# Writing out the steps of two looped stages in a graph-network kernel

## The chip, the core and the metric

The kernel runs on one core of one Trainium2 chip. The metric is the device time of one execution in microseconds (us). Three runs of the kernel before gave 3642.63, 3643.23 and 3644.43 us; their median is 3643.23 us.

## The reference

Two graph layers run over 50000 nodes of 160 channels (64 scalars, 32 vectors of three components) and 25000 edges, in float32. What the stages around the change compute is:

```python
def _eq_ln(x, w0, b0, w1):              # layer norm of scalars, rms norm of vectors
    s, v = _split(x)
    s = s - s.mean(axis=1, keepdims=True)
    s = s * rsqrt(square(s).mean(axis=1, keepdims=True) + EPS) * w0 + b0
    v = v * rsqrt(square(v).mean(axis=(1, 2), keepdims=True) + EPS) * w1[None, :, None]
# node stage: h = relu(layer norm of x), x1 = x + h, and the normed h for layer 0
# edge and scatter stages of two layers: gather, products, softmax, segment sums
# feed-forward stage, per node (a0 is one number per node):
s2, v2 = _eq_ln(x, ln2_w0, ln2_b0, ln2_w1)
fs, fv = _eq_lin(s2, v2, f1_ws, f1_bs, f1_wv)
fs, fv = fs * a0, fv * a0[:, :, None]
sc = silu(fs[:, :M0])
fv = fv * sigmoid(fs[:, M0:])[:, :, None]
os_, ov = _eq_lin(sc, fv, f2_ws, f2_bs, f2_wv)
return x + _merge(os_ * a0, ov * a0[:, :, None])
```

## The kernel before

The program is hand-ordered: every engine has its own instruction stream, and the streams meet at semaphores. Six stages follow each other: `prepare`, `nodes`, then for each of two layers `edges`, `softmax` and `scatter`, and at the end `feed`. Nodes are padded to 50176 rows.

`nodes` (L345) works on 28 groups of 128 x 14 rows. A step k of every engine does its share of a software pipeline: SP loads group k + 3, stores x1 of group k and the table g of group k - 1 (L392, L401, L405); ScalarE computes the norm with Relu for group k + 1 and the vector part of g for k - 1 (L425, L431); POOL adds x and h (L448); VectorE runs the chain of small instructions that turns row statistics into scales (L474 to L510) with statistics of group k between its links (L466, L468), then n_g (L529) and 14 statistics of group k + 2 (L460). Each link of the chain waits for the one before through a semaphore that counts VectorE's own instructions (`Tick`, L87).

`feed` (L1590) works on 49 groups of 128 x 8 rows, in two half groups ("units") on TensorE: transposes (L1813), three matmuls into f_pG, f_pH, f_pC, and three times four into f_pO (L1838 to L1840). VectorE's step is the chain (`Chain.run`, L185 to L216, and the bias, L222) with outputs (L1748) and statistics (L1706) between its links, the scaling (L1727 to L1730), the gates (L1739, L1740), the sum (L1712) and statistics (L1717, L1718). POOL stores the outputs with an adding DMA (L1689).

In both stages the function `steps` sets how the steps of an engine are written. The first and last ones are written out with k as a Python number. Those between stand in one `Fori` loop on each engine: in `nodes` 5 iterations of four steps (k = 3 to 22, after -1 to 2 and before 23 to 28), in `feed` 7 iterations of six (k = 4 to 45, after -1 to 3 and before 46 to 52). In a loop k is an expression of the loop's register, so each wait's value, each DMA's address and `a0[:, bass.ds(k - 1, 1)]` is computed by the engine's sequencer:

```python
            with run.Fori(0, LOOPS) as i:
                for b in range(XB):
                    step(i * XB + (3 + b), 3 + b, i)
```

The loops of `edges` (L807), `scatter` (L1420) and the radial network (L588) are others, with bodies of their own.

Of the kernel before, what the change touches and what calls it, by code (L numbers as in the profile page):

```python
# [37 lines left out]
NG = 14  # L38
# [305 lines left out]
def nodes(nc, io, w, S):  # L344

    with ExitStack() as ctx:
# [3 lines left out]
        XB, HB, GB = 4, 4, 2  # L350
# [10 lines left out]
        vec, r_ready, h_ready = sem("n_vec"), sem("n_r_ready"), sem("n_h_ready")  # L361
# [2 lines left out]
        pool_gate = sem("n_pool_gate")  # L364
        grp = lambda a: a.rearrange("(g p j) c -> g p j c", p=P, j=NG)
        xs, x1s, gs = grp(io["x"]), grp(io["x1"]), grp(io["g"])
        LOOPS = (S - 5) // XB
        FULL = 3 + XB * LOOPS

        def steps(run, step):  # L370

            for k in range(-1, 3):
                step(k, k, 0)
            with run.Fori(0, LOOPS) as i:
                for b in range(XB):
                    step(i * XB + (3 + b), 3 + b, i)
            for k in range(FULL, S + 1):
                step(k, k, 0)

        def uses(at, i, buffers):  # L380
# [3 lines left out]
        def inside(k, low, high):  # L384

            return not isinstance(k, int) or low <= k < high

        with nc.Block() as block:
# [63 lines left out]
            @block.vector  # L452
            def _(dve):
                v = nc.vector

                def row_stats(t, b, count):

                    dve.wait_ge(x_in[b], 16 * count)
                    for j in range(NG):
                        t.mark(v.bn_stats(stats[:, 0, j], x[:, b, j]))  # L460

                def relu_stats(t, b, k):

                    for j in range(NG):
                        dve.wait_ge(h_ready, NG * k + j + 1)
                        t.mark(v.bn_stats(stats[:, 1, j], h[:, b, j, 0:C0]))  # L466
                        yield
                        t.mark(v.bn_stats(stats[:, 2, j], h[:, b, j, C0:D]))  # L468
                        yield

                def factors(t, k, at, filler):

                    y, more = r[:, at % 2], lambda: next(filler, None)
                    a = t.mark(v.tensor_tensor(diff[:], stats[:, :, :, 1], stats[:, :, :, 4], ALU.subtract))  # L474
                    b = t.mark(v.tensor_tensor(total[:], stats[:, :, :, 1], stats[:, :, :, 4], ALU.add))
                    c = t.mark(v.tensor_tensor(scatter_[:], stats[:, :, :, 2], stats[:, :, :, 5], ALU.add))
                    t.wait(a)
                    a = t.mark(v.scalar_tensor_tensor(diff[:], diff[:], 0.25, diff[:], ALU.mult, ALU.mult))
                    t.wait(b)
                    b = t.mark(v.scalar_tensor_tensor(square[:, 2], total[:, 2], 0.25, total[:, 2], ALU.mult, ALU.mult))  # L480
                    t.wait(c)
                    c = t.mark(v.tensor_tensor(e[:], scatter_[:], share[:], ALU.mult))
                    more()
                    t.wait(a)
                    a = t.mark(v.tensor_tensor(diff[:], diff[:], floor[:], ALU.add))
                    t.wait(b)
                    more()
                    t.wait(a)
                    b = t.mark(v.tensor_tensor(diff[:, 2], diff[:, 2], square[:, 2], ALU.add))
                    more()  # L490
                    t.wait(b)
                    a = t.mark(v.tensor_tensor(e[:], e[:], diff[:], ALU.add))
                    more()
                    t.wait(a)
                    if inside(k, 3, S + 1):
                        dve.wait_ge(gv_ready, k - 2)
                    a = t.mark(v.tensor_scalar(y.bitcast(I32), e[:].bitcast(I32), -0.5, RSQRT_SEED, ALU.mult, ALU.add))
                    for n in range(3):
                        more()
                        t.wait(a)  # L500
                        a = t.mark(v.tensor_tensor(tmp[:], y, y, ALU.mult))
                        more()
                        t.wait(a)
                        a = t.mark(v.scalar_tensor_tensor(tmp[:], tmp[:], -0.5, e[:], ALU.mult, ALU.mult))
                        more()
                        t.wait(a)
                        a = t.mark(v.scalar_tensor_tensor(y, tmp[:], 1.5, y, ALU.add, ALU.mult))
                    more()
                    t.wait(a)
                    v.scalar_tensor_tensor(bias[:, at % 2], total[:, 0], -0.5, y[:, 0], ALU.mult, ALU.mult).then_inc(r_ready, 1)  # L510

                CHAIN = 19

                def ticks(k):
                    return CHAIN + (2 * NG if inside(k, 0, S) else 0) + (NG if inside(k, -1, S - 2) else 0)

                def step(k, at, i):
                    if isinstance(k, int):
                        t = Tick(dve, vec, 0, 0, before + sum(ticks(n) for n in range(-1, k)))
                    else:  # L520
                        t = Tick(dve, vec, k - 3, CHAIN + 3 * NG, before + sum(ticks(n) for n in range(-1, 3)))
                    t.done()
                    pieces = relu_stats(t, at % HB, k) if inside(k, 0, S) else iter(())
                    factors(t, k, at, pieces)
                    if inside(k, 1, S + 1):
                        dve.wait_ge(r_ready, k + 2)
                        if inside(k, 3, S + 1):
                            dve.wait_ge(g_out[(at - 1) % GB], 16 * uses(at - 3, i, GB))
                        v.tensor_tensor(g[:, (at - 1) % GB, :, 0:C0], h[:, (at - 1) % HB, :, 0:C0],  # L529
                                        r[:, at % 2, 1].unsqueeze(2).to_broadcast([P, NG, C0]), ALU.mult).then_inc(gs_ready, 1)  # L530
                    straight(pieces)
                    if inside(k, -1, S - 2):
                        row_stats(t, (at + 2) % XB, uses(at + 2, i, XB))
                    assert t.n == ticks(k)

                t = Tick(dve, vec, 0, 0)
                t.mark(v.memset(stats[:], 0.0))
                for n, (width, eps) in enumerate(((D, EPS), (C0, EPS), (CV, EPS / 3))):
                    t.mark(v.memset(share[:, n], 1.0 / width))
                    t.mark(v.memset(floor[:, n], eps))  # L540
                t.done()
                row_stats(t, 0, 1)
                before = t.n
                steps(dve, step)

# [841 lines left out]
def scatter(nc, io, w, flags, T, layer, vals, alpha):  # L1388
# [5 lines left out]
    with ExitStack() as ctx:  # L1394
# [18 lines left out]
        END = STEPS + 3 if net else STEPS  # L1413
        LOOPS = (STEPS - 5) // 2

        def steps(run, step):

            for k in range(-1, 3):
                step(k, k)
            with run.Fori(0, LOOPS) as i:  # L1420
                step(i * 2 + 3, 3)
                step(i * 2 + 4, 4)
            for k in range(3 + 2 * LOOPS, END):
                step(k, k)
# [165 lines left out]
def feed(nc, io, w, S):  # L1590
# [4 lines left out]
    R = 2 * FG  # L1595
    FN = FG * P
    XB, YB, NB = 3, 6, 2
    with ExitStack() as ctx:
# [8 lines left out]
        chain = Chain(nc, sb, R, ((D, EPS), (C0, EPS), (CV, EPS)))  # L1607
# [9 lines left out]
        vec, r_ready, scale_ready, h_ready, y_ready = sem("vec"), sem("r_ready"), sem("scale_ready"), sem("h_ready"), sem("y_ready")  # L1617
# [5 lines left out]
        xs, aggs, outs = grp(io["x1"]), grp(io["agg"]), grp(io["out"])  # L1623
        a0s = io["a0"].rearrange("(g p j) c -> p g (j c)", p=P, j=R)
        UNITS = 2 * S
        FIRST = 4
        LOOPS = (S - 2 - FIRST) // YB
        FULL = FIRST + YB * LOOPS

        def steps(run, step):  # L1630

            for k in range(-1, FIRST):
                step(k, k, 0)
            with run.Fori(0, LOOPS) as i:
                for b in range(YB):
                    step(i * YB + (FIRST + b), FIRST + b, i)
            for k in range(FULL, S + 4):
                step(k, k, 0)

        def group(n):
# [15 lines left out]
        with nc.Block() as block:  # L1657
# [42 lines left out]
            def _(dve):  # L1700
# [51 lines left out]
                def ticks(k):  # L1752
                    return (chain.TICKS if later(k, -1) and (not isinstance(k, int) or k <= S) else 0) + (2 if group(k - 1) else 0) \
                        + (2 * R if group(k) else 0) + (R if group(k + 2) else 0)

                def step(k, at, i):
                    if isinstance(k, int):
                        t = Tick(dve, vec, 0, 0, before + sum(ticks(n) for n in range(-1, k)))
                    else:
                        t = Tick(dve, vec, k - FIRST, chain.TICKS + 2 + 3 * R, before + sum(ticks(n) for n in range(-1, FIRST)))  # L1760
                    ends = outputs(2 * k - 7, k - 4, (at - 4) % YB, 1) if unit(2 * k - 7) else iter(())
                    heads = row_stats(t, k + 2, (at + 2) % XB, uses(at + 2, i, XB)) if group(k + 2) else iter(())
                    if group(k - 1) or group(k + 1):
# [24 lines left out]
                t = Tick(dve, vec, 0, 0)  # L1788
# [7 lines left out]
                before = t.n  # L1796
# [299 lines left out]
```

## Time and profile before

| | |
|---|---|
| median of three runs | 3643.23 us |
| the profiled execution's own time | 3639.49 us |
| its span | 3637.8 us |
| mean granted TensorE clock | 0.939 |
| node stage, first to last chain start of VectorE | 38.9 to 369.4 us |
| feed-forward stage, first to last chain start | 2871.6 to 3589.7 us |
| DMA traffic | 340.43 MB |

The span runs from the first to the last instruction of the program. Engine names in the rows are PE (TensorE), PEld (its weight loads), DVE (VectorE), ACT (ScalarE), POOL and SP; a q behind a name (DVEq, SPq) is the engine's sequencer, which waits, branches, computes registers and issues DMAs while the engine is idle or works off what is queued. "issue" as a releaser is idle time for which no semaphore is to be seen. L474 is line 474 of the kernel before. The step time of a stage is read as the distance between the starts of the first chain instruction (L474 in the node stage, L185 in the feed-forward stage) in two steps that follow each other.

### The profile page before, as it was taken

The numbers are of one execution on the slowest core, as the hardware profiler recorded it, in microseconds if no ns is written. First come the engines' busy times: TensorE is split into PE (matmuls) and PEld (weight loads), VectorE is DVE, ScalarE is ACT, GpSimd is POOL, SyncE is SP. The second block draws the span as 40 slices with busy tenths as digits, with TensorE's granted clock in tenths as the row PEclk, the third lists the DMA queues.
The fourth block names the chain that finished last, engine by engine and source line by source line (L and its number), as shares of the span: only waits on it lengthen the run. The fifth ranks groups of instructions, "written<-read, shape, count | busy, mean of one in ns | idle before, by whom it ended". The sixth has DMA issues, their size and how long they took to land. (4 is left out here: it accounts for less than half of the span.)

```text
span 3637.8 us, 85213 instructions
## 1 busy us (share of the span) xinstructions
PE 2558.9 (70%) x16950; PEld 2178.5 (60%) x16950; DVE 3057.5 (84%) x15101; ACT 2163.3 (59%) x6676; POOL 1535.2 (42%) x1308
## 2 busy tenths in 40 slices
PE   0000699999999488865676777774477398888888
PEld 0000599999998377754666666663355266666666
DVE  7899799999999877768889899888744599999996
ACT  4788566666666244435656666563244377777775
POOL 2344555555553388864444444440377211111111
PEclk9999999999999699988989998897799699999999
DMA  4777322222221155541111111110011355555553
GB/s 185 297 281 277 134 80 87 87 87 80 87 87 58 26 69 68 69 58 46 44 46 48 43 46 48 45 44 10 23 50 50 113 127 131 133 130 131 132 136 51
DMA packets 149392, 340.43 MB, mean 94 GB/s; under 512 B 41514, under 2 KB 84554, under 8 KB 138496
## 3 DMA queue, kind: packets, MB, share of 16 engines
q0 software_dynamic: 89664, 121.73, 18.0%
q1 hardware_dynamic: 59584, 217.37, 16.6%
q14 instruction: 125, 1.02, 0.1%
q8 instruction: 19, 0.31, 0.0%
HBM read 178.80 MB, written 167.15 MB: 95 GB/s over the span
## 5 line engine op out<-in xcount | busy, mean ns | idle before, releaser
L884 PE MATMUL e_tp<-weights_all,e_normed 128*128 128x128 f32 x1176 | 211.9, 293 | 522.6 <-DMA e_normed<-table_g,dst 372.2
L937 ACT COPY e_turned<-e_tp 128x384 f32<-128x384 f32 x980 | 467.5, 477 | 57.2 <-PE e_tp L884 56.2
L884 PEld LDWEIGHTS e_tp<-weights_all,e_normed 128*128 128x128 f32 x1176 | 154.9, 155 | 552.3 <-issue 412.5
L1447 POOL DMA_INDIRECT out<-a_rows,row x196 | 311.8, 1591 | 151.5 <-ACT a_rows L1523 126.5
L1689 POOL DMA_DIRECT2D out<-f_o x98 | 83.5, 852 | 692.0 <-DVE f_o L1748 684.7
L857 POOL DMA_INDIRECT e_rows<-out,src x196 | 199.9, 1020 | 380.7 <-ACT e_u L974 325.8
L857 POOL DMA_INDIRECT e_normed<-table_g,src x196 | 203.9, 1040 | 306.3 <-PE e_tp L884 282.0
L1523 ACT COPY a_rows<-a_out 128x160 f32<-128x160 f32 x394 | 115.4, 293 | 331.5 <-DMA out<-a_rows,row 185.7
L1479 PE MATMUL a_out<-weights_l,a_turned 128*128 128x160 f32 x788 | 205.8, 343 | 115.2 <-ACT a_turned L1518 111.7
L896 PE MATMUL e_mm<-weights_l,e_turned 128*128 128x160 f32 x784 | 191.7, 328 | 124.0 <-ACT e_turned L937 121.7
L1063 DVE TENSOR_TENSOR e_parts_a<-e_mm,edge_y 128x288 f32<-128x288 f32 x392 | 179.3, 458 | 113.6 <-ACT e_msg L946 71.8
L1450 POOL DMA_INDIRECT table_agg<-a_rows,row x196 | 193.4, 986 | 189.2 <-ACT a_rows L1523 137.7
L1567 DVE SCALAR_TENSOR_TENSOR a_sums<-a_sums,same,a_weighted 128x160 f32<-128x160 f32 x392 | 150.8, 385 | 131.9 <-PE a_tp L1468 118.0
L1838 PE MATMUL f_pO<-weights_ff,f_f 128*128 128x160 f32 x784 | 192.1, 327 | 68.8 <-DVE f_o L1748 68.8
L1479 PEld LDWEIGHTS a_out<-weights_l,a_turned 128*128 128x128 f32 x788 | 119.1, 191 | 201.6 <-ACT a_turned L1518 186.1
L448 POOL TENSOR_TENSOR n_x<-n_x,n_h 128x2240 f32<-128x2240 f32 x28 | 137.8, 4921 | 234.0 <-DVE n_g L529 185.5
L857 POOL DMA_INDIRECT e_rows<-out,dst x196 | 201.5, 1028 | 63.4 <-issue 49.3
L857 POOL DMA_INDIRECT e_normed<-table_g,dst x196 | 200.0, 1021 | 65.0 <-issue 64.4
L899 PE MATMUL e_mm<-weights_l,e_rad_in 128*128 128x224 f32 x784 | 223.3, 368 | 0.0
L1886 ACT ACTIVATE f_y<-f_x,f_bias,f_r 128x160 f32<-128x160 f32 x392 | 166.7, 508 | 90.6 <-DVE f_bias L222 90.4
L896 PEld LDWEIGHTS e_mm<-weights_l,e_turned 128*128 128x128 f32 x784 | 126.9, 203 | 149.4 <-issue 129.3
L1838 PEld LDWEIGHTS f_pO<-weights_ff,f_f 128*128 128x128 f32 x784 | 123.2, 196 | 142.4 <-DVE f_o L1748 129.8
(302 smaller groups left out, 10018.4 us busy)
## 6 DMA issues: line engine op xcount, KB each, us to landing
n_x<-in_x SPq DMA_DIRECT2D x28, 1120.0 KB, 7.6
out<-n_x SPq DMA_DIRECT2D x28, 1120.0 KB
table_g<-n_g SPq DMA_DIRECT2D x28, 1120.0 KB, 4.9
table_agg<-e_fill SPq DMA_DIRECT2D x49, 640.0 KB
f_x<-out SPq DMA_DIRECT2D x49, 640.0 KB
f_agg<-table_agg SPq DMA_DIRECT2D x49, 640.0 KB, 4.1
out<-f_o POOLq DMA_DIRECT2D x98, 320.0 KB, 4.5
r_rad_in<-in_attr SPq DMA_DIRECT2D x49, 128.0 KB
```

What stands on the lines that cost most here:

```text
L857: nc.gpsimd.indirect_dma_start(to, None, table, bass.IndirectOffsetOnAxis(ap=at, axis=0), bounds_check=bound).then_inc(gathered[j], 16)
L884: last = nc.tensor.transpose(tp[:, slot, c * P:(c + 1) * P], src[:, c * P:(c + 1) * P], w["ident"])
L896: nc.tensor.matmul(o[:, 0:D], T0, l["in0"], start=True, stop=False)
L899: last = nc.tensor.matmul(o[:, D:D + WN], rad_in[:, j * P:(j + 1) * P], l["rad"], start=True, stop=True)
L937: nc.scalar.copy(turned[:, KINDS.index(kind), j % RING], tp[:, slot, 0:3 * P]).then_inc(tp_moved, 1)
L1063: return v.tensor_tensor(out.rearrange("p (m a c) -> p m a c", m=3, a=3), vec3(x).unsqueeze(1).to_broadcast([P, 3, 3, C1]), y[:, 1:10].rea ...
L1447: dma = nc.gpsimd.indirect_dma_start(table, to, rows[:, i % EG], None, bounds_check=bound, oob_is_err=False, compute_op=ALU.add)
L1450: dma = nc.gpsimd.indirect_dma_start(table, to, rows[:, i % EG], None, bounds_check=bound, oob_is_err=False)
L1479: nc.tensor.matmul(out[:, j % RING, 0:D], turned[:, j % RING, 0:P], l["p0"], start=True, stop=False)
L1567: v.scalar_tensor_tensor(sums[:, j], sums[:, (j - 1) % EG], flags["same"][:, tile], weighted[:, j], ALU.mult, ALU.add).then_inc(sum_ready, 1)
L1838: nc.tensor.matmul(out, f0[:, slot, at], c["ov0"], start=True, stop=True)
L1886: nc.scalar.activation(y[:, (at + 1) % YB, j], x[:, (at + 1) % XB, j], ACT.Relu, bias=bias[:, at % 2, j:j + 1], scale=r[:, at % 2, 0, j:j ...
```

## The change

In both stages `steps` writes all steps out, with k as a Python number: 30 steps in `nodes` and 54 in `feed`. The two loops, their constants and the two branches that counted ticks by a loop register are gone. What each step computes, its buffers, waits and their values are as before; the other stages' loops stay. The lines of the changed kernel are 7 lower from `nodes` on and 18 lower in `feed`'s steps.

```diff
--- before.py
+++ after.py
@@ -364,17 +364,10 @@
         pool_gate = sem("n_pool_gate")
         grp = lambda a: a.rearrange("(g p j) c -> g p j c", p=P, j=NG)
         xs, x1s, gs = grp(io["x"]), grp(io["x1"]), grp(io["g"])
-        LOOPS = (S - 5) // XB
-        FULL = 3 + XB * LOOPS
 
         def steps(run, step):
 
-            for k in range(-1, 3):
-                step(k, k, 0)
-            with run.Fori(0, LOOPS) as i:
-                for b in range(XB):
-                    step(i * XB + (3 + b), 3 + b, i)
-            for k in range(FULL, S + 1):
+            for k in range(-1, S + 1):
                 step(k, k, 0)
 
         def uses(at, i, buffers):
@@ -515,10 +508,7 @@
                     return CHAIN + (2 * NG if inside(k, 0, S) else 0) + (NG if inside(k, -1, S - 2) else 0)
 
                 def step(k, at, i):
-                    if isinstance(k, int):
-                        t = Tick(dve, vec, 0, 0, before + sum(ticks(n) for n in range(-1, k)))
-                    else:
-                        t = Tick(dve, vec, k - 3, CHAIN + 3 * NG, before + sum(ticks(n) for n in range(-1, 3)))
+                    t = Tick(dve, vec, 0, 0, before + sum(ticks(n) for n in range(-1, k)))
                     t.done()
                     pieces = relu_stats(t, at % HB, k) if inside(k, 0, S) else iter(())
                     factors(t, k, at, pieces)
@@ -1623,19 +1613,11 @@
         xs, aggs, outs = grp(io["x1"]), grp(io["agg"]), grp(io["out"])
         a0s = io["a0"].rearrange("(g p j) c -> p g (j c)", p=P, j=R)
         UNITS = 2 * S
-        FIRST = 4
-        LOOPS = (S - 2 - FIRST) // YB
-        FULL = FIRST + YB * LOOPS
 
         def steps(run, step):
 
 
-            for k in range(-1, FIRST):
-                step(k, k, 0)
-            with run.Fori(0, LOOPS) as i:
-                for b in range(YB):
-                    step(i * YB + (FIRST + b), FIRST + b, i)
-            for k in range(FULL, S + 4):
+            for k in range(-1, S + 4):
                 step(k, k, 0)
 
         def group(n):
@@ -1754,10 +1736,7 @@
                         + (2 * R if group(k) else 0) + (R if group(k + 2) else 0)
 
                 def step(k, at, i):
-                    if isinstance(k, int):
-                        t = Tick(dve, vec, 0, 0, before + sum(ticks(n) for n in range(-1, k)))
-                    else:
-                        t = Tick(dve, vec, k - FIRST, chain.TICKS + 2 + 3 * R, before + sum(ticks(n) for n in range(-1, FIRST)))
+                    t = Tick(dve, vec, 0, 0, before + sum(ticks(n) for n in range(-1, k)))
                     ends = outputs(2 * k - 7, k - 4, (at - 4) % YB, 1) if unit(2 * k - 7) else iter(())
                     heads = row_stats(t, k + 2, (at + 2) % XB, uses(at + 2, i, XB)) if group(k + 2) else iter(())
                     if group(k - 1) or group(k + 1):
```

VectorE, the head of the node loop's body in the kernel before (n_stats, n_total and the like are the chain's small tiles; REGISTER_ALU and ISA rows are the sequencer's):

```order
L374 UNCONDITIONAL_BRANCH
L374 ISA
L474 TENSOR_TENSOR n_diff<-n_stats 128x42
L475 TENSOR_TENSOR n_total<-n_stats 128x42
L476 TENSOR_TENSOR n_scatter<-n_stats 128x42
L87 REGISTER_ALU
L478 SCALAR_TENSOR_TENSOR n_diff<-n_diff 128x42
L87 REGISTER_ALU
L480 SCALAR_TENSOR_TENSOR n_square<-n_total 128x14
L87 REGISTER_ALU
L482 TENSOR_TENSOR n_e<-n_scatter,n_share 128x42
L465 ISA
```

And its tail, behind the last statistics of the fourth step:

```order
L460 BN_STATS n_stats<-n_x 128x6 x14
L374 REGISTER_ALU
L374 COMPARE_AND_BRANCH
```

The same place in the changed kernel:

```order
L467 TENSOR_TENSOR n_diff<-n_stats 128x42
L468 TENSOR_TENSOR n_total<-n_stats 128x42
L469 TENSOR_TENSOR n_scatter<-n_stats 128x42
L471 SCALAR_TENSOR_TENSOR n_diff<-n_diff 128x42
L473 SCALAR_TENSOR_TENSOR n_square<-n_total 128x14
L475 TENSOR_TENSOR n_e<-n_scatter,n_share 128x42
L459 BN_STATS n_stats<-n_h 128x6
```

No instruction of the engine has moved against another; the sequencer's rows between them, and the branch back, are gone.

VectorE, the middle of a looped step of the feed-forward stage before, from the bias to the gates:

```order
L87 REGISTER_ALU
L1769 REGISTER_ALU
L222 SCALAR_TENSOR_TENSOR f_bias<-f_sum,f_r 128x8
L1723 REGISTER_ALU
L1725 REGISTER_ALU
L1727 ISA
L1727 COPY f_norm<-f_a 128x8
L1728 TENSOR_TENSOR f_r<-f_r,f_a 128x16
L1730 TENSOR_TENSOR f_norm<-f_y,f_r 128x8x64
L87 REGISTER_ALU
L1738 ISA
L1739 SCALAR_TENSOR_TENSOR f_f<-f_gate,f_pG 64x512
```

and in the changed kernel:

```order
L222 SCALAR_TENSOR_TENSOR f_bias<-f_sum,f_r 128x8
L1709 COPY f_norm<-f_a 128x8
L1710 TENSOR_TENSOR f_r<-f_r,f_a 128x16
L1712 TENSOR_TENSOR f_norm<-f_y,f_r 128x8x64
L1721 SCALAR_TENSOR_TENSOR f_f<-f_gate,f_pG 64x512
L1722 SCALAR_TENSOR_TENSOR f_f<-f_gate,f_pC 128x512
```

Here too only the sequencer's own rows are gone. On VectorE as a whole 3027 rows of the program become 5478; on TensorE, which has no part in the node stage, 1120 become 2310.

## Rows read from the trace of the kernel before

**Rows 1.** The page, busy time of each engine over the whole span.
```profile
PE 2558.9 (70%) x16950; PEld 2178.5 (60%) x16950; DVE 3057.5 (84%) x15101; ACT 2163.3 (59%) x6676; POOL 1535.2 (42%) x1308
```
**Rows 2.** Waits, 81.6 to 319.4 us (node loop): who waited, us in total, times, longest.
```profile
DVE n_diff L474 <- issue: 11.8, 4, 3.0
DVE n_stats L466 <- issue: 9.9, 5, 2.5
```
**Rows 3.** Timeline, VectorE, node stage: start us, us long, engine, line, operation, [idle before <-releaser].
```profile
81.56 0.23 DVE L474 TENSOR_TENSOR n_diff<-n_stats 128x42 f32<-128x42 f32 x1
...
103.60 0.23 DVE L474 TENSOR_TENSOR n_diff<-n_stats 128x42 f32<-128x42 f32 x1
...
114.35 0.23 DVE L474 TENSOR_TENSOR n_diff<-n_stats 128x42 f32<-128x42 f32 x1
...
127.97 0.23 DVE L474 TENSOR_TENSOR n_diff<-n_stats 128x42 f32<-128x42 f32 x1 [2.99 <-issue]
...
131.21 0.23 DVE L466 BATCH_NORM_STATS2 n_stats<-n_h 128x6 f32<-128x64 f32 x1 [2.42 <-issue]
...
319.49 0.23 DVE L474 TENSOR_TENSOR n_diff<-n_stats 128x42 f32<-128x42 f32 x1
...
330.15 0.23 DVE L474 TENSOR_TENSOR n_diff<-n_stats 128x42 f32<-128x42 f32 x1
```
**Rows 4.** Timeline of SP's queue and VectorE, 312 to 335 us: a load's issue, its first reader.
```profile
313.13 0.35 SPq L392 DMA_DIRECT2D n_x<-in_x  x1
...
326.87 0.31 DVE L460 BATCH_NORM_STATS2 n_stats<-n_x 128x6 f32<-128x160 f32 x1
```
**Rows 5.** The page, DMA issues: count, KB each, median us to landing.
```profile
n_x<-in_x SPq DMA_DIRECT2D x28, 1120.0 KB, 7.6
```
**Rows 6.** Windows: PE, PEld, DVE, ACT, POOL busy (x), PEclk, DMA share, GB/s.
```profile
319.50:340.80 21.30, 0.00 (x0) 0.00 (x0) 21.18 (x126) 19.26 (x57) 9.84 (x2) 1.00 0.86 323
```
**Rows 7.** Waits, 2922 to 3548 us (feed-forward loop).
```profile
DVE f_diff L185 <- issue: 10.6, 6, 2.0
```
**Rows 8.** Timeline, VectorE, feed-forward stage: first instruction of seven steps.
```profile
2921.82 0.19 DVE L185 TENSOR_TENSOR f_diff<-f_stats 128x24 f32<-128x24 f32 x1
...
3011.70 0.20 DVE L185 TENSOR_TENSOR f_diff<-f_stats 128x24 f32<-128x24 f32 x1 [2.03 <-issue]
...
3026.43 0.20 DVE L185 TENSOR_TENSOR f_diff<-f_stats 128x24 f32<-128x24 f32 x1
...
3041.02 0.20 DVE L185 TENSOR_TENSOR f_diff<-f_stats 128x24 f32<-128x24 f32 x1
...
3548.44 0.19 DVE L185 TENSOR_TENSOR f_diff<-f_stats 128x24 f32<-128x24 f32 x1
...
3562.60 0.19 DVE L185 TENSOR_TENSOR f_diff<-f_stats 128x24 f32<-128x24 f32 x1
...
3576.32 0.19 DVE L185 TENSOR_TENSOR f_diff<-f_stats 128x24 f32<-128x24 f32 x1
```
**Rows 9.** Timeline, VectorE: a looped step (3046, 3047 us) and two written-out ones.
```profile
3046.59 0.18 DVE L1727 COPY f_norm<-f_a 128x8 f32 x1 [0.22 <-DVE f_bias L222]
...
3047.89 0.69 DVE L1739 SCALAR_TENSOR_TENSOR f_f<-f_gate,f_pG 64x512 f32<-64x512 f32 x1 [0.33 <-DVE f_norm L1730]
...
3554.88 0.69 DVE L1739 SCALAR_TENSOR_TENSOR f_f<-f_gate,f_pG 64x512 f32<-64x512 f32 x1 [0.26 <-DVE f_norm L1730]
...
3568.59 0.69 DVE L1739 SCALAR_TENSOR_TENSOR f_f<-f_gate,f_pG 64x512 f32<-64x512 f32 x1 [0.62 <-PE f_pO L1840]
```
**Rows 10.** DMA queues, instruction queue: 81.6 to 319.4 (node loop): packets, MB, share.
```profile
q14 instruction: 29, 0.24, 0.3%
```
**Rows 11.** The same queue, 319.5 to 372 us (node stage, steps written out).
```profile
q14 instruction: 4, 0.03, 0.1%
```
**Rows 12.** The same queue, 3548.5 to 3637 us (feed-forward stage, steps written out).
```profile
q14 instruction: 3, 0.02, 0.1%
```
**Rows 13.** One source line, VectorE's sequencer, L1635: ns min/median/max, first and last start us.
```profile
L1635 DVEq COMPARE_BRANCH  x7: 55/63/74, 3006.6 to 3545.5; - x7
```

## The prediction

> **What bounds the two stages now.** I read the page first, then the waits inside each loop's window, then the timeline at the places where a step begins. The page gives VectorE 84% of the span, the most of any engine [rows 1]. That is an average over all stages, so each stage has to say for itself who ends last.
>
> In the node loop (81.6 to 319.4 us) VectorE waits for nobody: not for a load, not for ScalarE, not for POOL. Its only waits worth a row are 11.8 us in 4 pieces before L474, the first instruction of a step, and 9.9 us before L466, six instructions on, both put down to "issue" [rows 2]. The timeline shows where they fall. From one step's L474 to the next it is 10.75 us (103.60 to 114.35). Then comes a step of 13.62 us, which ends with L474 at 127.97 after 2.99 us of idling, and L466 of the step behind it idles for another 2.42 us [rows 3]. The step that begins at 114.35 is k = 6, the fourth of the loop's first iteration, and 127.97 is k = 7, the first of the second; so the first gap lies at the jump back to the loop's head. It comes four times, once for each jump taken in 5 iterations. The node stage is VectorE's, with a hole of 5.4 us at each jump.
>
> The feed-forward loop (2921.8 to 3548.4 us) looks the same with one gap instead of two: 10.6 us before L185, 6 times for 6 jumps taken [rows 7], 2.03 us at 3011.70 [rows 8]. There a second thing shows. Between the jumps a looped step takes 14.59 us (3026.43 to 3041.02), and k = 46, the first step written out behind the loop, takes 14.16 us (3548.44 to 3562.60) with the same 8 + 8 + 8 statistics, the same chain, outputs and gates [rows 8]. The looped step idles 0.22 us before L1727 and 0.33 us before L1739; behind the loop the former is too short to be listed and the latter is 0.26 us [rows 9]. In between stand the REGISTER_ALU and ISA rows that compute the values of the waits; they can only run when the sequencer has caught up with the engine.
>
> **The change part by part.** It takes away the jumps, the computed values on all engines, and adds program that is run once. No DMA, buffer, wait value or order of engine instructions changes, and no queue is passed by anything.
>
> *Node stage.* The looped part lasts from 81.56 to 319.49, 237.93 us for 20 steps, 11.90 a step. Its written-out form can be read behind the loop: 319.49 to 330.15, 10.66 us, while loads and both stores still run at 323 GB/s and VectorE is busy for 21.18 of 21.30 us [rows 3, 6]. So 20 x 10.66 = 213.2 us, a gain of 24.7 us. 21.7 us of it are the stalls [rows 2], the other 3.0 us are computed wait values. The bounds: the step cannot be under 10.66, since VectorE then hardly idles; at the far end only the jumps' gaps go, and the step stays at the mean of the three before the first jump, (114.35 - 81.56) / 3 = 10.93 us [rows 3]: 20 x 10.93 = 218.6, a gain of 19.3 us. I take 10.66, as it is the written-out code itself.
>
> What could be late next is the load. One that is issued at 313.13 lands a median 7.6 us later, at 320.7, and is first read at 326.87 [rows 4, 5]: 6.1 us to spare in a row of steps that already run at 10.66. The DMA share there is 0.86 [rows 6], so room is left.
>
> *Feed-forward stage.* The looped part lasts from 2921.82 to 3548.44, 626.62 us for 42 steps, 14.92 a step. The written-out k = 46 takes 14.16 [rows 8]. It has one load less beside it than most, so I take 14.2: 42 x 14.2 = 596.4, a gain of 30.2 us. 10.6 us are the stalls [rows 7], 42 x 0.39 = 16.4 us the computed values, and the other 3 us what follows a stall (the step after the jump takes 14.73, 3011.70 to 3026.43, not 14.59). Bounds: at 14.16 the gain is 31.9 us; if the looped 14.59 remains and only the stalls go, 626.62 - 42 x 14.59 = 13.8 us.
>
> What is late next is TensorE. At k = 47, where VectorE has less to do, its L1739 waits 0.62 us for f_pO and the step takes 13.72 us [rows 8, 9]. That is TensorE's pace, 0.5 us under the 14.2 that I use, so VectorE stays the bound, though not by much.
>
> *Other engines.* ScalarE, POOL, SP and TensorE lose their jumps and computed values too. I cost that at nothing: in both loops they wait for VectorE, and they go on doing so. The edge and scatter stages keep their code, and start 25 us earlier.
>
> *The sum.* 24.7 + 30.2 = 54.9 us. Against the profiled execution's 3639.49 us that is 3584.6; the median of the runs is 3.7 us above it, and 3643.2 - 54.9 = **3588.3 us**.
>
> **The rivals.**
>
> *A. Straight code has to be loaded too, and the stalls come back oftener.* A stall at a jump goes with traffic on the instruction queue: 29 packets in the node loop [rows 10]. Code that is run once needs each of its packets once. The written-out steps took 4 packets in 52.5 us [rows 11] and 3 in 88.5 us [rows 12]; by those rates the new code takes 213 x 4 / 52.5 + 596 x 3 / 88.5, some 36 packets. If the engine stood 2.99 us [rows 3], the dearest stall of the trace, for each, that is 108 us, less the 54.9 gained: slower by 53 us, 3696 us. It decides above 54.9 / 36 = 1.5 us a packet. Against it: VectorE's steps behind the node loop run at 10.66 with no gap though packets arrive there. The Trainium skill states this rule ("Runtime: NRT & Kernel Launch", section "Instruction fetch mechanics"): fetching is sequential and ahead, and a taken branch to a page that isn't held forces a fetch before anything runs. By that rule, the trace agrees: the gaps of 2.99 and 2.42 us stand behind jumps only. Chance 3%.
>
> *B. A loop costs no more than its branch.* VectorE's compare-and-branch takes 63 ns [rows 13]; 12 of them are 0.8 us, and the time would be 3642.4 us, no change. This needs the "issue" gaps to be of another make than the jumps, say contention that comes back elsewhere. Their count, 4 and 6 for 4 and 6 jumps taken, speaks against it. The Trainium skill prices a compare-and-branch at about 108 ns ("Advanced Engine Details and Errata", section "Control Flow Timing"); by that figure alone 12 would be an estimated 1.3 us and the time 3641.9. Chance 3%.
>
> *C. The node stage's transfers take over.* Each step moves three groups of 1120 KB. If the rest after each jump is what lets the DMA queues catch up, the stage keeps its 11.90 us a step and only the feed-forward part is won: 3643.2 - 30.2 = 3613.0 us. For it: a share of 0.86 [rows 6]. Against it: the load has as much to spare after several steps without a jump as I worked out above. Chance 4%.
>
> *D. TensorE keeps the feed-forward step.* At k = 47 it was the one waited for. If its pace under the full load is 14.59, not 13.72, only the stalls go: 24.7 + 13.8 = 38.5, 3604.7 us. Chance 8%.
>
> **How the numbers follow.** The forecast with its bounds has the remaining 82%: 3643.2 - (24.7 + 31.9) = 3586.6 at the one end, 3643.2 - (19.3 + 13.8) = 3610.1 at the other; below it some us for what a steadier beat gives back on the ramps. The range is 3580 to 3611 us; it takes in D, and leaves out A, B and most of C, 10% in all. What a measurement of this kernel can tell from no change is about 0.2%, 7.3 us. Faster by more: forecast, C and D, 94%. Within: B, 3%. Slower: A, 3%.
>
> **What would show it.** Right: no "issue" gap above 1 us on VectorE in either stage; L474's successor starts 10.66 us apart through the whole node stage, L185 14.2 us apart in the other; the stages shorter by 25 and 30 us; edge and scatter stages within a few us of before; far fewer packets of the instruction queue. Wrong: gaps of 2 to 3 us strewn over the written-out code (A), waits for n_x on VectorE (C), waits for f_pO or f_pC before the gates in every step (D).

## The result and the profile after

The changed kernel takes 3580.42 us (median of four runs, 3575.72 to 3580.98), the kernel before 3642.93 us beside it. The ratio is 0.9825, with a 95% interval of 0.9808 to 0.9842: about 62.5 us faster. On the scale of the runs shown ahead of the prediction that is 0.9825 x 3643.23 = 3579.5 us. The forecast was 3588.3 with a range down to 3580.0. So the gain of 54.9 us was too small, by 7.6 us against the two medians and by 8.8 us on that scale, and the range just misses the time. The profiled executions, 3639.49 and 3580.58 us, lie 58.9 us apart.

The page of the changed kernel: busy time of each engine, and the two instruction queues (packets, MB, share).

```profile
PE 2566.6 (72%) x16950; PEld 2182.5 (61%) x16950; DVE 3051.6 (85%) x15101; ACT 2165.5 (61%) x6676; POOL 1536.3 (43%) x1308
q8 instruction: 42, 0.69, 0.1%
q14 instruction: 98, 0.80, 0.1%
```

The instruction queues of the kernel before, whole span:

```profile
q14 instruction: 125, 1.02, 0.1%
q8 instruction: 19, 0.31, 0.0%
```

Together that is 144 packets before and 140 now, 1.33 and 1.49 MB. The forecast named far fewer packets as a sign of being right. That came in the node stage, below, but not in the kernel as a whole.

The number of instructions on each engine is that of [rows 1] and its busy time nearly so: only idle time has gone. The waits in the node stage, 81 to 294 us, show no VectorE row any more; the two that end at "issue" in [rows 2] have no counterpart. These are all rows of that view:

```profile
POOL n_x L441 <- DVE n_g L519: 108.6, 19, 5.7
ACT n_h L418 <- DVE n_bias L503: 21.6, 20, 1.2
POOL n_x L441 <- ACT n_h L418: 6.1, 1, 6.1
```

VectorE's timeline there answers to [rows 3]; L467 is the line that was L474. The first and the last row are k = 3 and k = 23, the two between k = 7 and k = 8.

```profile
81.07 0.23 DVE L467 TENSOR_TENSOR n_diff<-n_stats 128x42 f32<-128x42 f32 x1
...
123.69 0.23 DVE L467 TENSOR_TENSOR n_diff<-n_stats 128x42 f32<-128x42 f32 x1
...
134.34 0.23 DVE L467 TENSOR_TENSOR n_diff<-n_stats 128x42 f32<-128x42 f32 x1
...
294.26 0.23 DVE L467 TENSOR_TENSOR n_diff<-n_stats 128x42 f32<-128x42 f32 x1
```

The step from k = 7 to k = 8 takes 10.65 us (13.35 before), the 20 steps together 213.19 us, where the forecast had 213.2. In the feed-forward stage the rows that answer to [rows 8] are k = 4, two steps of what was the loop, and k = 46 to 48:

```profile
2895.40 0.20 DVE L185 TENSOR_TENSOR f_diff<-f_stats 128x24 f32<-128x24 f32 x1
...
3022.68 0.19 DVE L185 TENSOR_TENSOR f_diff<-f_stats 128x24 f32<-128x24 f32 x1
3036.81 0.20 DVE L185 TENSOR_TENSOR f_diff<-f_stats 128x24 f32<-128x24 f32 x1
...
3490.06 0.19 DVE L185 TENSOR_TENSOR f_diff<-f_stats 128x24 f32<-128x24 f32 x1
...
3504.20 0.19 DVE L185 TENSOR_TENSOR f_diff<-f_stats 128x24 f32<-128x24 f32 x1
...
3517.53 0.19 DVE L185 TENSOR_TENSOR f_diff<-f_stats 128x24 f32<-128x24 f32 x1
```

The 42 steps take 594.66 us, 14.16 each with four that take 14.25 to 14.4; most take 14.13 to 14.15. The windows of the two stages (PE, PEld, DVE, ACT, POOL busy, PEclk, DMA share, GB/s) answer to [rows 6]:

```profile
81.10:294.20 213.10, 0.00 (x0) 0.00 (x0) 211.75 (x1260) 191.53 (x561) 98.50 (x20) 1.00 0.86 324
2895.40:3490.00 594.60, 549.58 (x3199) 402.31 (x3199) 574.05 (x2521) 482.91 (x1096) 71.48 (x84) 1.00 0.58 139
```

VectorE is busy for 211.75 of 213.10 us in the first, at the same DMA share and rate that the two written-out steps had before, now without rest for 20 steps. The instruction queue of the node stage's steps (81.1 to 294.2 us) answers to [rows 10]; the two lines behind it are those of the feed-forward steps (2895.5 to 3490 us):

```profile
q14 instruction: 16, 0.13, 0.1%
...
q8 instruction: 28, 0.46, 0.3%
q14 instruction: 36, 0.29, 0.1%
```

16 packets are what rival A had counted on for the node stage. For the feed-forward stage it had 20, and 64 came; its count left out q8, which has 4 packets in the window of [rows 12].

### The profile page after: what moved, and what is told of

Read it like the earlier page. It is cut to its first block and busy times, and to the rows that moved or that the text cites. A ratio compares the mean times of both kernels' runs of the same rounds, so it can differ in the third digit from the quotient of the medians.

```text
span 3578.8 us, 81965 instructions
## 1 busy us (share of the span) xinstructions
PE 2566.6 (72%) x16950; PEld 2182.5 (61%) x16950; DVE 3051.6 (85%) x15101; ACT 2165.5 (61%) x6676; POOL 1536.3 (43%) x1308
## 5 line engine op out<-in xcount | busy, mean ns | idle before, releaser
L847 POOL DMA_INDIRECT e_normed<-table_g,src x196 | 205.6, 1049 | 301.7 <-PE e_tp L874 280.6
L1513 ACT COPY a_rows<-a_out 128x160 f32<-128x160 f32 x394 | 115.1, 292 | 330.5 <-DMA out<-a_rows,row 183.0
L874 PE MATMUL e_tp<-weights_all,e_prod 128*128 128x128 f32 x1176 | 208.6, 290 | 0.1
```

The source lines that it names most:

```text
L847: nc.gpsimd.indirect_dma_start(to, None, table, bass.IndirectOffsetOnAxis(ap=at, axis=0), bounds_check=bound).then_inc(gathered[j], 16)
L874: last = nc.tensor.transpose(tp[:, slot, c * P:(c + 1) * P], src[:, c * P:(c + 1) * P], w["ident"])
```

## The experiments

A table of stages serves all of them. It is worked out from the profiles: "nodes" and "feed" reach from the first to the last chain start of VectorE (L474 or L185 of the kernel before), "to edges" from there to TensorE's first matmul into e_mm, "edge 0" and "edge 1" from the first such matmul of a layer to the last.

```
us             nodes  to edges  edge 0  edge 1   feed    median   ratio (95% interval)
before         330.5    28.6    764.3   839.3   718.1
before_again   330.4    28.7    763.1   842.1   719.4   3642.09   1.0002 (0.9993 to 1.0011)
changed        305.7    26.3    763.2   840.8   685.9   3580.42   0.9825 (0.9808 to 0.9842)
after_again    305.7    26.3    763.7   842.9   686.1   3582.26   0.9831 (0.9817 to 0.9844)
node_only      305.7    26.3    763.3   841.6   720.5   3616.76   0.9926 (0.9912 to 0.9939)
feed_only      330.4    26.4    763.2   841.3   685.3   3604.72   0.9899 (0.9884 to 0.9914)
dve_only       305.6    28.6    763.9   838.9   686.6   3583.11   0.9842 (0.9829 to 0.9856)
others_only    330.1    26.3    762.8   840.7   720.8   3639.23   0.9992 (0.9983 to 1.0001)
two_iter       313.5    26.4    763.0   840.8   712.9   3616.24   0.9919 (0.9906 to 0.9933)
edges_body2    305.8    26.4    763.4   835.5   686.4   3579.86   0.9828 (0.9812 to 0.9843)
edges_body3    305.8    26.3    763.5   878.1   686.7   3622.03   0.9945 (0.9929 to 0.9960)
all_out        305.8    26.3    757.2   831.2   687.0   3562.45   0.9771 (0.9758 to 0.9784)
pool_feed      330.4    26.5    763.3   837.6   724.7   3643.90   1.0004 (0.9994 to 1.0013)
rest_feed      330.3    28.6    763.4   839.8   685.0   3606.00   0.9902 (0.9886 to 0.9919)
```

**One stage alone.** `node_only` writes out the node stage, `feed_only` the other:

```diff
-            for k in range(-1, 3):
-                step(k, k, 0)
-            with run.Fori(0, LOOPS) as i:
...
+            for k in range(-1, S + 1):
+                step(k, k, 0)
```

> Only the node stage is written out; the feed-forward stage keeps its loop. Theory 1 (each stage gains what its own VectorE loses at jumps and in computed values, and nothing else): VectorE's node steps 10.65 us throughout, the stage 25 us shorter, total near 3618 us, ratio 0.993. Theory 2 (part of the 62.5 us gained comes from the stages between, whose code now lies elsewhere in the program): the softmax and the starts of edge and scatter stages move by some us as well, and this kernel differs from 3618 by 3 to 5 us. Rival (transfers limit the node stage): under 20 us of gain, with waits for n_x.

> Only the feed-forward stage is written out. Theory 1: steps of 14.14 us instead of 14.59 and no gaps of 1.5 to 2 us, the stage 32 us shorter, total near 3611 us, ratio 0.991. Since the program ahead of this stage is word for word that of before, theory 2 wants the stages ahead unchanged to 1 us. If the two halves add up (25 + 32 = 57) and the whole gives 62.5, about 5 us belong to neither.

Each stage gains by itself what it gains in the whole: 24.8 us and some 33 us. The gains add up within the noise: (1 - 0.9926) + (1 - 0.9899) = 0.0175 is what the whole gives. That the two agree so closely is luck, as each ratio is known to about 0.0015, some 5 us, and both halves contain the 2.3 us of the next sentences. Transfers do not limit the node stage. Theory 2 of the first expectation is right in one place only, the stretch "to edges", 28.6 us against 26.3; that `feed_only` has 26.4 there, with nothing changed ahead of it, contradicts what I had said of it; this is taken up below.

**One engine alone.** In both stages only VectorE, or all but VectorE, are written out:

```diff
+            if run is nc.vector:
+                for k in range(-1, S + 1):
+                    step(k, k, 0)
+            else:
...
```

> Only VectorE's stream is written out in both stages; TensorE, ScalarE, POOL and SP keep their loops. Theory (VectorE is the bound and the only one whose jumps stall): within 6 us of the fully written-out kernel, near 3582 us. Rival (another engine's computed waits or jumps also stand on the path, TensorE's above all): VectorE then waits for f_pC or f_pO in feed-forward steps behind a jump, and the total is 3595 us or more.

> The mirror: all but VectorE written out, VectorE keeps both loops. Theory: the gaps of 2.99 and 2.42 us and of 1.5 to 2 us stay, steps stay at 10.75 to 10.93 and 14.59 us, total within 8 us of before, 3635 to 3643 us. Rival: 3630 us or less, if the others' loops cost on the path.

VectorE alone has nearly everything: its stages take 305.6 and 686.6 us, its ratio's interval overlaps the changed kernel's. The others alone give 2.4 us between the medians (no change to 6 us by the interval), and 2.3 us of that lie in the stretch "to edges"; the stages gain nothing. VectorE's waits in `others_only`, in the node loop and in the feed-forward loop, repeat those of [rows 2, 7] (lines are 4 and 8 higher here, but for L185):

```profile
DVE n_diff L478 <- issue: 11.0, 4, 2.9
DVE n_stats L470 <- issue: 10.4, 5, 2.7
```

```profile
DVE f_diff L185 <- issue: 10.3, 6, 1.8
DVE f_norm L1735 <- DVE f_bias L222: 9.6, 42, 0.3
```

The 9.6 us before the scaling copy belong to computed values, 42 times 0.23 us. In `dve_only` that row is down to 0.4 us:

```profile
DVE f_norm L1735 <- DVE f_bias L222: 0.4, 2, 0.3
```

**Jumps or computed values.** `two_iter` keeps both loops and makes their bodies longer, so that each jumps back once:

```diff
-            with run.Fori(0, LOOPS) as i:
-                for b in range(XB):
-                    step(i * XB + (3 + b), 3 + b, i)
+            with run.Fori(0, LOOPS) as i:
+                for b in range(BODY):
+                    step(i * BODY + (3 + b), 3 + b, i)
```

BODY is 8 in the node stage and 18 in the other (where YB stood).

> Both loops stay, with bodies of 8 steps (nodes) and 18 steps (feed-forward), each run twice, so that one jump is taken per stage instead of 4 and 6; 16 and 36 steps still compute their wait values. Theory (two separate costs: jumps, and computed values of 0.1 to 0.3 us a node step and 0.45 us a feed-forward step): one pair of gaps of 2.99 and 2.42 us and one of 1.5 to 2 us remain, feed-forward steps stay at 14.59 us, total 3580.4 + 8 + 18 = about 3607 us. Rival (the jumps are all of it, the values cost nothing): 3588 us.

Two costs, as the theory has it: looped steps far from the jump still take 14.58 to 14.62 us at best, and the rival's 3588 is far off. But 3616.2 is 9 us above my figure. Some looped steps took 14.8 to 14.9, which is not explained here, and the one feed-forward jump cost more than six small ones had led to expect. VectorE's and TensorE's timelines at that jump:

```profile
3174.74 0.20 DVE L185 TENSOR_TENSOR f_diff<-f_stats 128x24 f32<-128x24 f32 x1 [3.16 <-issue]
```

```profile
3176.80 1.09 PE L1815 MATMUL f_pS<-weights_all,f_norm 128*128 128x128 f32 x4 [4.62 <-issue]
```

TensorE's body, three times as long as the 1035 instructions that the trace of before counts between two of its branches, now stalls too, for 4.62 us, and the two steps around the jump take 17.83 and 18.28 us, 6.9 us more than two looped steps.

**What makes a jump stall.** The edge stages' loops never stalled before, with 139 (layer 0) and 168 (layer 1) instructions of VectorE from branch to branch, counted in the trace; the node loop has 400 and the feed-forward loop 625. From the changed kernel, VectorE's edge loops alone get bodies of two or three steps:

```diff
+                n = 3
+                with run.Fori(0, len(LOOPED) // n) as i:
+                    for b in range(n):
+                        body(groups(i * n + b, LOOPED.start), i * (n * U) + (b * U + units_before(LOOPED.start)), KINDS, True, KINDS[0])
```

> From the written-out kernel: VectorE's loops of the two edge stages, which show no gap at their jumps with a body of one step, get a body of two steps, each half as often run; the other engines are as they are. Theory (a jump stalls when the body is longer than what the engine holds, whatever stage it is in): with about 260 and 340 instructions a gap of 2 us or more may begin to show behind some jumps, no more than 46 of them. Rival (the stall belongs to the node and feed-forward stages' DMA traffic or semaphores): none.

> The same with a body of three steps (about 400 and 500 instructions, as long as the node loop's body). Theory: VectorE idles for 2 to 5.5 us at each of the 2 x 14 jumps taken, with more packets on the instruction queue; the time grows by what of it isn't hidden by the other engines, between 0 and 28 x 5.4 = 150 us. Rival: no gap and no change.

With 260 and 324 instructions there is no gap. With three steps layer 1 has 480, and VectorE idles behind every one of the 14 jumps, as expected. The stage grows from 840.8 to 878.1 us, and the profiled spans lie just as far apart (3578.8 and 3616.6 us). Its VectorE row of the waits, 1662 to 2500 us:

```profile
DVE e_stats L1170 <- issue: 35.4, 14, 2.7
```

Layer 0, with 381 instructions, has no row put down to "issue". It stalls all the same. Its waits, 409 to 1136 us, have a VectorE row that neither the changed kernel nor `edges_body2` has there:

```profile
DVE e_acc_c L1056 <- ACT vals L959: 32.5, 14, 2.4
```

These are 14 gaps for 14 jumps, and none in the steps between. ScalarE is not what ended them. The sequencer's first row behind the branch computes a register and waits for no semaphore, and it comes late itself. Here are branch and first row at one jump of `edges_body3`, then at one of `edges_body2` (ns min/median/max, first and last start us):

```profile
L799 DVEq COMPARE_BRANCH  x1: 63/63/63, 630.9 to 630.9; - x1
L799 DVEq FUSED_REGOPS  x1: 74/74/74, 633.8 to 633.8; - x1
...
L799 DVEq COMPARE_BRANCH  x1: 56/56/56, 615.1 to 615.1; - x1
L799 DVEq FUSED_REGOPS  x1: 74/74/74, 615.4 to 615.4; - x1
```

From the end of the branch to that row it is 2.7 to 3.0 us at all 28 jumps of `edges_body3`, with 381 instructions as with 480, and 0.22 to 0.27 us at all 44 of `edges_body2`. Layer 0's stage is no longer for it (763.5 us), since VectorE does not set its pace. The instruction queue tells the same. For `edges_body3` it has in layer 0 (409 to 1136 us), then in layer 1 (1662 to 2500 us):

```profile
q14 instruction: 77, 0.63, 0.3%
...
q14 instruction: 92, 0.75, 0.3%
```

`edges_body2` has 6 and 8 packets in these windows. So packets at every jump and the stall go together, and the name that a view gives to a gap can mislead. The theory stands: the length of the body decides, and the limit lies between 324 and 381 instructions for the places that these loops have. That the stall is the loading of code is inferred from the packets and from the rule below; no trace shows the engine waiting for a packet.
**Is straight code ever late?** `all_out` writes out the edge and scatter stages' loops as well, on TensorE, ScalarE and VectorE:

```diff
-            with run.Fori(0, len(LOOPED)) as i:
-                body(groups(i, LOOPED.start), i * U + units_before(LOOPED.start), KINDS, True, KINDS[0])
+            for g in LOOPED:
+                body(groups(g, 0), units_before(g), KINDS, True, KINDS[0])
...
-            with run.Fori(0, LOOPS) as i:
-                step(i * 2 + 3, 3)
-                step(i * 2 + 4, 4)
-            for k in range(3 + 2 * LOOPS, END):
+            for k in range(3, END):
                 step(k, k)
```

> The edge and scatter stages' loops are written out too, on TensorE, ScalarE and VectorE (SP's small loops stay). Theory (only a stall at a jump and values computed on the engine that sets the pace cost time; these loops show no gap at a jump, and other engines or DMAs set the pace of most of their steps): 0 to 20 us under the written-out kernel's 3580.4. Rival A (computed values cost here as in the feed-forward stage, 0.45 us a step over 2 x 47 and 2 x 44 steps): 60 to 80 us under. Rival B (straight code must be loaded, and here in four more stages): slower than 3580 by over 20 us.

It beats both: 3562.45 us, ratio 0.9771, 18 us under the changed kernel. The edge stages give 6.0 and 9.6 us of that, and the first scatter stage 2.9; from profile to profile layer 1's edge stage moves by 5 us, that scatter stage by 1 to 3. The second scatter stage is 0.8 us longer. Layer 0's edge stage is TensorE's, layer 1's waits in turns for several, so computed values weigh little, as expected. The page counts far more code loaded:

```profile
q8 instruction: 147, 2.41, 0.3%
q14 instruction: 223, 1.83, 0.2%
```

370 packets, and VectorE has one gap put down to "issue" that is longer than 0.8 us in the whole span, at the start of the feed-forward stage, where all kernels have it. As the name of a gap can mislead, the time is the better sign: of the four stages that are newly written out three are shorter and one is 0.8 us longer. VectorE's longest waits in the edge stage of layer 1 (3.2 us, for e_rows) end right behind the landing of that DMA.

**How much is chance.** Both kernels again, with second profiles:

> The kernel before, unchanged, with a second profile. The profiled execution of the first had 3639.49 us against a median of 3643.2 of its runs. Theory 1 (that execution was a fast one by chance, in its feed-forward stage above all): this profile shows a feed-forward stage of about 720 us rather than 718.1, and a total above 3640 us. Theory 2 (the gap lies elsewhere): the stage is 718 us again and the edge stages differ. The ratio to itself should hold 1 within 0.15%.

> The written-out kernel, unchanged, with a second profile. If the node and feed-forward stages are set by VectorE's own instructions alone, they come out at 305.7 and 685.9 us again to within 0.5 us, and what scatter there is lies in the edge and scatter stages; total near 3580 us.

The written-out stages come out the same to 0.2 us. The looped feed-forward stage is 719.4 us here, between 718.1 and 720. Over the five profiles that loop it on VectorE it is 718.1 to 724.7, median 720.5, and over the eight that write it out 685.0 to 687.0, median 686.2. So the first profile, on which I made the sum, caught the shortest of five. Two of the five, `others_only` and `pool_feed`, have POOL written out, and their looped steps between jumps take 14.66 to 14.67 us where the others have 14.59; why is open. The two pairs of the same two kernels give the stage's gain as 32.2 us and 719.4 - 686.1 = 33.3 us. What varies is the aftermath of a jump. Two windows of the kernel before, the step after the third jump and the one behind it:

```profile
3190.90:3206.90 16.00, 13.11 (x57) 10.22 (x56) 13.79 (x61) 9.53 (x22) 1.70 (x2) 0.79 0.47 116
3206.90:3221.50 14.60, 13.78 (x84) 10.39 (x83) 13.76 (x62) 12.62 (x30) 1.70 (x2) 1.00 0.48 120
```

In the first TensorE ran at a granted clock of 0.79 (part of it at 1.2 instead of 2.4 GHz) after it had idled for 2.89 us until VectorE's f_o, and VectorE then waited for it (f_pC, 1.3 us). In the changed kernel the clock is 1.00 over all 42 steps. The edge stage of layer 1 moves by 5 us from profile to profile with unchanged code.

**The 2.3 us that belong to neither stage.** The stretch "to edges" has two values. In `pool_feed` and `rest_feed` the feed-forward stage is written out on POOL alone, and on all but POOL:

```diff
+            if run is nc.gpsimd:
+                for k in range(-1, S + 4):
+                    step(k, k, 0)
+            else:
...
```

> The kernel before with POOL's stream alone written out in the feed-forward stage, all others looped. Between the node stage's last chain and TensorE's first matmul of the edge stage the profiles show either 28.6 us (before, twice, and VectorE alone written out) or 26.3 us (all others), with POOL's first gather 2.1 us late behind a packet of the instruction queue in the former. Theory (it is POOL's own program that lies with a boundary there, and its length anywhere moves that): 26.3 us here, total within 3 us of before. Rival (another engine's code): 28.6 us.

> The mirror: all but POOL written out in the feed-forward stage, POOL looped. Theory: 28.6 us between node stage and edge stage, and a total near 3607 us (feed-forward written out gave 3604.7 with 26.4 us there), with feed-forward steps of 14.14 us. Rival: 26.3 us there and 3604.7 us.

26.5 and 28.6 us: it is POOL's own program, and its length behind the place matters. Its length ahead of the place does too, as `node_only` and `two_iter` have 26.3 and 26.4 us with POOL's feed-forward stage looped. POOL's first gather of the edge stage in `pool_feed` and then in `rest_feed`:

```profile
387.67 1.25 POOL L857 DMA_INDIRECT e_normed<-table_g,src  x1 [15.65 <-issue]
```

```profile
389.51 1.25 POOL L857 DMA_INDIRECT e_normed<-table_g,src  x1 [17.83 <-issue]
```

In the kernel before a packet of the instruction queue starts 2.06 us ahead of that gather, and so it is, at 2.06 to 2.17 us, in the three other profiles with 28.6 or 28.7 us; no profile with 26.3 to 26.5 us has a packet in the 3 us ahead of it. That it is this packet which POOL waits for is read from the times, not shown by itself; why code elsewhere in POOL's program shifts it stays open. The total of `pool_feed` shows nothing of the 2 us, since its feed-forward stage took 724.7 us, in part by the looped steps of 14.66 us.

## Where the prediction failed, and what of it was right

Two terms of the sum failed: the feed-forward stage's gain, put at 30.2 us, measured 32.2 to 33.3; and the other stages, put at nothing, gave 2.3 us. The mechanism was right.

- *VectorE bounds both stages, and its jumps stall.* Right. `dve_only` holds nearly the whole gain and `others_only` next to none.
- *Node stage, 24.7 us.* Right: 330.5 to 305.7, 24.8 us. The load, named as next late, is never waited for: one issued at 191.63 us was first read at 205.6.
- *Feed-forward stage, 30.2 us.* The mechanism is right, this term of the sum is mis-sized: the two pairs of profiles give 32.2 and 33.3 us, and the medians of five and of eight 34.3. Two parts. I rounded the written-out step up from 14.16 to 14.2 "as it has one load less beside it"; the 42 steps average 14.16 with the loads in them, and 596.4 - 594.66 = 1.7 us. And I took one execution's aftermath of the stalls (TensorE's clock, then a wait for TensorE) for the usual, where it was the least of five; against the second profile's pair that is 1.1 us. The remaining 0.2 us lies outside the 42 steps.
- *Other stages unchanged.* This failed by 2.3 us, on POOL's way into the edge stage. I had looked at where loops lie in the new program, not at where stages begin.
- *Range.* The parts give 24.8 + 32.2 + 2.3 = 59.3 us and, by the second pair, 24.8 + 33.3 + 2.3 = 60.4. The measured 62.5 us, whose interval begins at about 58, agrees within the noise; the first profiled execution of the kernel before was 3.4 us under its median, and that of the changed kernel was not, which is the difference to the first pair. I set the lower end by the bounds of two terms, both from one execution of the kernel before, with some 7 us for the rest; the scatter of that execution against the others (3.7 us under their median) should have widened it. That the time fell out of the range by half a us, and not just inside, is chance.
- *Rival A, straight code stalls.* Refuted: no such gap in the written-out node and feed-forward stages, and `all_out` is faster still with 370 packets. But the sign "far fewer packets" failed: 144 before, 140 now.
- *Rival B, a loop costs its branch.* Refuted by `two_iter` and `edges_body3`: the branch takes 63 ns [rows 13], what follows it 2 to 5.4 us where the body is long.
- *Rival C, transfers.* Refuted: 0.86 DMA share held over 20 steps with no wait. *Rival D, TensorE.* Refuted: its waits on VectorE's side come to 0.7 us in 42 steps.

## What to carry to other kernels

Take the length of a loop's body per engine: where VectorE's had 381 instructions or more it stalled at every jump, at 324 and less never, and TensorE's did not at 1035. Look at the first row of the sequencer behind the branch: 0.2 us after it or 3 us. A view can put such a gap down to another engine as well as to "issue". Where that engine sets the pace of the stage, write the loop out or shorten it on that engine alone; where it doesn't, the stall is free. Where a written-out copy of a step stands beside the loop in the same trace, its time is the time after the change; take it as it stands. Make the sum from more than one profile of the kernel before, since what follows a stall is not the same in each.

## What was not expected of the hardware

Computing wait values in the sequencer costs 0.45 us in a step of 14.6 where dependent instructions stand close together (f_bias to the gates), and only 0.1 to 0.3 us in one of 10.7. A loop whose body grows from 324 to 381 instructions stalls its sequencer for 2.7 to 3.0 us at each jump, as one of 480 does, though the waits name ScalarE for it. And the length of POOL's own program elsewhere changed the start of a stage by 2.1 us.
